# The head of the second expert stage moved into the last mixer block

## Chip, cores and metric

The kernel runs on one core of a Trainium2 chip. The metric is the time on the device in microseconds, the median of several executions. A profile is one further execution; its span, from the first to the last instruction, is a little shorter than its own time.

## The reference

2048 tokens of width 512 (16 tiles of 128) go through three residual stages.

```
x = x + 0.5 * ffn(layernorm(x))     # expert stage 1
x = x + mixer(layernorm(x))         # 8 groups of heads, 4 blocks of 512 tokens
x = x + 0.5 * ffn(layernorm(x))     # expert stage 2

ffn(x):  logits = x @ gate_w.T                  # 8 experts
         w, i = top_k(logits, 2); w = softmax(w)
         out = sum over the two of w * (x @ expert_w[i] + expert_b[i])
mixer(x): z, xBC, dt = split((x @ W_in + b_in) * mup)
         xBC = silu(causal convolution of 4 taps); scan of the state; y + D*x
         y * silu(z), RMS norm over each group of 256, @ W_out + b_out
```

Both expert stages share all weights. Layernorm has no weights of its own.

## The kernel before

The residual `xres` (16 tiles of 128x512, fp32) stays in SBUF throughout. Matmuls that need fp32 are done with a high and a low part of both operands: three products for one (`THREE`). The program has three blocks, one behind the other; at the end of each all engines meet.

Block 1 is expert stage 1 (`mix_*` with `mixes[0]`). It also writes the split expert weights to DRAM (`w_parts`, 16 MB), since the mixer needs their place in SBUF.

Block 2 is the mixer: 32 steps, group by group and in each group four blocks of 512 tokens. An object `At(g, k)` names a step, and `vector_block`, `scalar_block`, `tensor_block`, `pool_block` and `sync_block` write one step for each engine; a step works ahead on the next one. The last step `At(7, 3)` has none behind it. On PE its order is `inside_chunks` (L1061), `state_products` (L1074), `across_chunks` (L1091), `sum_squares` (L1099) and four times `out_tile` (L1116). DVE makes the chunk states (L1374, L1376), the gated y (`finish_y`, L1395, L1400), its low part (`split_y_lo`, L1308), the mean square (L1363), and adds each output tile into `xres` (`add_out`, L1386). ACT takes y and its squares (`take_y`, L1253, L1254). POOL adds the squares (L1450) and takes the root (L1456).

Block 3 is expert stage 2 (`mix_*` with `mixes[1]`), in this order:

- DVE takes the statistics of four tiles at a time (`norm_stats`, L339, L342), POOL the power (`norm_rstd`, L361), DVE normalises (`norm_apply`, L356) into `xn`, which holds 8 tiles; tiles 8 to 15 therefore wait for the store of the tiles in their place.
- SP stores each four tiles of `xn` to `xn_rows` in DRAM (L403), 1 MB each, and then loads the biases, broadcast to all partitions (L410).
- POOL issues the fetches of the split weights behind each power, two experts at a time (`fetch_expert`, L388): 16 transfers of 1 MB.
- PE turns each tile (`norm_turn`, L375: four transposes), ACT copies it out of its bank (L519), and PE makes the gate products (L436: eight matmuls of 8 columns).
- DVE chooses the two experts of each token, four tiles at a time (L597 to L609), and then makes from counts and ranks the table by which tokens are sorted into 39 tiles of one expert each (L613 to L663). PE helps with L451 to L461. Ahead of L637 DVE waits for all stores of `xn_rows`.
- The expert loop has 39 tiles: POOL gathers 128 rows (L558, an indirect DMA), PE turns them (L471), ACT and DVE split them (L533, L683), PE makes 12 matmuls (L480), DVE adds the bias (L692), POOL scatters the result to `pair_rows` (L552). Ahead of the loop PE waits for all weights.
- SP loads the pairs back (L418), DVE adds them with their gates (L714), SP stores the output (L425).

Each engine works its instructions in the order written; only semaphores order them against each other. POOL's fetches, gathers and scatters are issued by POOL, the stores and the other loads by SP. In front of the first gather PE's expert loop can't start: PE waits first for the gathered rows (`xg_in`) and for `xg_ready`, which DVE raises when the biases are in:

```
pe.wait_ge(m.xg_in[u], i * 16 + (m.xg_before + 16))
pe.wait_ge(m.xg_ready, m.at(SLOT_STEPS, i * U + u + 1))
```

Of the kernel before, what the change touches and what calls it, by code (L numbers as in the profile page):

```python
# [20 lines left out]
P = 128  # L21
F32 = mybir.dt.float32
# [9 lines left out]
D = 512  # L32
# [7 lines left out]
MAX_SLOT_TILES = 2 * NT + NE - 1  # L40
PAIR = 1
# [24 lines left out]
STEPS_PER_GROUP = NQ * CT * (TAPS - 2)  # L66

# [40 lines left out]
def build(nc, hidden, w_in, b_in, conv_w, conv_b, a_log, d_param, dt_bias, norm_w, w_out, b_out,  # L108
          mup, gate_w, expert_w, expert_b, out):
    ctx = ExitStack()  # L110
    with ctx:
# [56 lines left out]
        s_mix, s_last = sem("dve_mixer_step"), sem("dve_last_step")  # L168
# [49 lines left out]
        class Mix:  # L218
# [32 lines left out]
            def allocate(self, stack):  # L251

                def sb(name, shape, dt=F32, stack=stack):
                    return stack.enter_context(nc.sbuf_tensor(f"{self.name}_{name}", shape, dt))


                with ExitStack() as early:
                    self.w_raw = sb("w_raw", [P, NE * KD * D], F32, early)
                self.y_pick = self.w_raw[:, :].rearrange("p (j t d) -> p j t d", j=2, t=NT)
                w_lo = sb("w_lo", [P, NE * KD * D], F32R)  # L260
                self.w = [sb("w_hi", [P, NE * KD * D], F32R), w_lo]
                self.eb = sb("eb", [P, NE * D])

# [13 lines left out]


                with ExitStack() as early:
# [3 lines left out]
                    self.logits = sb("logits", [P, NT, NE], F32, early)  # L283
                    self.best = sb("best", [P, NT, 8], F32, early)
                    self.best_at = sb("best_at", [P, NT, 8], U32, early)
                    self.pick = sb("pick", [P, 2, NT], F32, early)
                    self.one_hot = sb("one_hot", [P, 2, NE, NT], F32, early)
                    self.sent = sb("sent", [P, NE, NT], F16, early)
                    self.cum = sb("cum", [P, NE, NT], F16, early)
                    self.rank = sb("rank", [P, NE, NT], F32, early)  # L290

                with ExitStack() as early:
                    self.hot_low = sb("hot_low", [P, 2 * NT, P], F16, early)
                    self.hot_tile = sb("hot_tile", [P, 2 * NT, MAX_SLOT_TILES], F16, early)
# [11 lines left out]
        all_stored = sem("all_stored")  # L306
        mid = Norm("mid")
# [6 lines left out]
        g_done, b_done, b_out_sb, ident4_made, no_steps_made, bank4_cleared = (  # L314
            sem("g_done"), sem("b_done"), sem("b_out_sb"), sem("ident4_made"), sem("no_steps_made"), sem("bank4_cleared"))
# [80 lines left out]
        def mix_sync(sp, m, last):  # L396
            nm = m.norm

            for q in range(NQ):
                for e in {0: (0, 1), 1: (2,), 2: (3, 4)}.get(q, ()) if m is mixes[0] else ():  # L400
                    load_expert(sp, m, e)
                sp.wait_ge(nm.xn_ready, nm.at(NT, (q + 1) * QT))
                sp.dma_start(xn_rows[q * BLK:(q + 1) * BLK, :].rearrange("(t p) d -> p t d", p=P), m.xn[:, q % 2, :, :]  # L403
                             ).then_inc(nm.stored[q % 2], 16)

            if m is mixes[0]:
                for e in range(5, NE):
                    load_expert(sp, m, e)
                sp.wait_ge(params_T, 1)
            sp.dma_start(m.eb[:], expert_b.rearrange("e d -> (e d)").partition_broadcast(P)).then_inc(bias_in, 16)  # L410
            if m is mixes[0]:
                keep_experts(sp, m)
# [7 lines left out]
            if last:  # L420

                ends = [QT, 2 * QT, 3 * QT] + list(range(3 * QT + 1, NT + 1))
                for a, e in zip([0] + ends, ends):
                    sp.wait_ge(m.picked, e)
                    sp.dma_start(out_rows[:, a:e, :], xres[:, a:e, :]).then_inc(all_stored, 16)  # L425
                sp.wait_ge(all_stored, 16 * len(ends))

        def mix_tensor(pe, m, after_ranks=None):
# [18 lines left out]
            gate(NT // PAIR - 1)  # L447
# [1474 lines left out]
```

## Time and profile before

| | |
|---|---|
| time, median of 3 runs | 1418.7 us (1416.38 to 1423.32) |
| profiled execution | 1423.64 us, span 1421.8 us, mean clock granted to TensorE 0.908 |
| busy: PE, DVE, ACT, POOL | 1180.3, 1039.2, 532.0, 331.0 us |
| block 1 | up to some 270 us |
| mixer, with its preparation | to 1178.7 us |
| block 3 up to its first expert matmul | 1179.07 to 1255.91 us |
| the 39 tiles of its loop | to 1379.55 us |
| load of pairs, last adds, output | to 1421.8 us |

Busy time adds what an engine's instructions took, and the clock is a share of 2.4 GHz: 0.50 is the lower of its two levels, 1.2 GHz. A row of a timeline merges instructions of one line; in brackets stands how long the engine had been idle and what released it.

### The profile page before, as it was taken

What the parts mean: (1) busy time and instruction counts of PE and PEld (TensorE: products, weight loads), DVE (VectorE), ACT (ScalarE), POOL (GpSimd) and SP (SyncE); (2) the same over time, 40 slices, a digit from 0 to 9 for tenths busy, and PEclk for the clock granted to TensorE, in tenths of its full rate; (3) what the DMA queues carried; (4) which work ended last, traced back from release to release, by engine and by line L of the source; (5) the groups of instructions that cost most, each with busy time, mean ns of one, the idle gap of its engine ahead of it and who ended that gap; (6) DMA issues with size and microseconds to landing.
All of it is one profiled execution on the core that took longest, in us unless ns stands there. A gap on an engine that the chain in (4) does not pass through costs nothing. (4 is left out here: it accounts for less than half of the span.)

```text
span 1421.8 us, 26048 instructions
## 1 busy us (share of the span) xinstructions
PE 1180.3 (83%) x7619; PEld 972.2 (68%) x7620; DVE 1039.2 (73%) x1632; ACT 532.0 (37%) x1200; POOL 331.0 (23%) x315
## 2 busy tenths in 40 slices
PE   5757993189579999999999899999999977589980
PEld 5646883167458777777777787777777767568870
DVE  6652334997778999899989889998898865533336
ACT  2401110156744545545444535454544431111110
POOL 1044661350011111111121111111111113046640
PEclk9999997599779999999999899999999985579995
DMA  9469446215572432543334325324434206934449
GB/s 358 178 265 402 166 162 219 93 45 178 150 212 78 119 89 70 120 110 70 111 88 101 87 70 129 86 72 114 107 76 114 62 1 266 384 112 164 164 136 354
DMA packets 111937, 209.17 MB, mean 147 GB/s; under 512 B 13710, under 2 KB 40954, under 8 KB 107542
## 3 DMA queue, kind: packets, MB, share of 16 engines
q1 hardware_dynamic: 96832, 150.86, 34.6%
q0 software_dynamic: 14784, 57.68, 11.4%
q8 instruction: 22, 0.36, 0.1%
q14 instruction: 21, 0.17, 0.0%
q10 hardware_dynamic: 278, 0.10, 0.0%
HBM read 145.67 MB, written 62.91 MB: 147 GB/s over the span
## 5 line engine op out<-in xcount | busy, mean ns | idle before, releaser
L1035 PE MATMUL bank<-xn_hi,w_hi 128*128 128x512 f32 x512 | 207.9, 406 | 12.8 <-DVE w_lo L1294 12.8
L1035 PE MATMUL bank<-xn_lo,w_hi 128*128 128x512 f32 x512 | 200.8, 392 | 0.0
L1035 PE MATMUL bank<-xn_hi,w_lo 128*128 128x512 f32 x512 | 200.8, 392 | 0.0
L1116 PE MATMUL bank<-wo_hi,y_both 128*128 128x512 f32 x512 | 178.0, 420 | 0.0
L692 DVE TENSOR_TENSOR mix_y_sb<-bank,mix_eb 128x512 f32<-128x512 f32 x78 | 53.9, 691 | 169.4 <-issue 97.6
L1312 DVE SCALAR_TENSOR_TENSOR x_c<-x_raw,par,x_c 128x512 f32<-128x512 f32 x192 | 168.5, 892 | 10.6
L1334 DVE TENSOR_TENSOR_SCAN wts<-a_flat,ident 128x512 f32<-128x512 f32 x128 | 152.3, 1211 | 4.7 <-DMA a_flat<-a_rows 4.7
L1450 POOL TENSOR_TENSOR z_c<-z_c 128x512 f32<-128x512 f32 x32 | 48.5, 1516 | 431.5 <-ACT z_c L1254 431.5
L533 ACT CAST mix_xg_T_hi<-bank 128x512 fp32r<-128x512 f32 x78 | 45.8, 587 | 259.9 <-PE bank L471 259.9
L480 PE MATMUL bank<-mix_w_hi,mix_xg_T_hi 128*128 x312 | 131.2, 421 | 11.4 <-issue 11.4
L1386 DVE SCALAR_TENSOR_TENSOR xres<-bank,rs_grp,xres 128x512 f32<-128x512 f32 x128 | 91.2, 745 | 48.7 <-PE bank L1116 25.6
L480 PE MATMUL bank<-mix_w_hi,mix_xg_T_lo 128*128 x312 | 124.2, 398 | 0.0
L480 PE MATMUL bank<-mix_w_lo,mix_xg_T_hi 128*128 x312 | 123.7, 396 | 0.0
L1035 PEld LDWEIGHTS bank<-xn_hi,w_hi 128*128 128x128 f32 x512 | 97.0, 189 | 38.1 <-DVE w_lo L1294 13.2
L1116 PEld LDWEIGHTS bank<-wo_hi,y_both 128*128 128x128 f32 x512 | 104.5, 204 | 22.6 <-DVE xres L1386 0.5
L558 POOL DMA_INDIRECT mix_xg<-xn_rows,mix_table x78 | 78.0, 1000 | 174.8 <-DVE mix_place L663 96.4
L1243 ACT ACTIVATE x_tok<-bank,dt_tok 128x64 f32<-128x64 f32 x512 | 108.6, 363 | 12.8 <-PE bank L1047 12.6
L1035 PEld LDWEIGHTS bank<-xn_hi,w_lo 128*128 128x128 f32 x512 | 96.8, 189 | 20.7
L1035 PEld LDWEIGHTS bank<-xn_lo,w_hi 128*128 128x128 f32 x512 | 97.1, 190 | 18.5
L1116 PE MATMUL bank<-wo_lo,y_both 128*128 128x512 f32 x256 | 105.5, 412 | 0.0
L552 POOL DMA_INDIRECT pair_rows<-mix_y_sb,mix_place x78 | 77.3, 991 | 60.2 <-DVE mix_y_sb L692 51.6
L1357 DVE TENSOR_TENSOR wts<-wts,g_in 128x1024 f32<-128x1024 f32 x64 | 77.5, 1211 | 4.8
(239 smaller groups left out, 2162.4 us busy)
## 6 DMA issues: line engine op xcount, KB each, us to landing
a_flat<-a_rows SPq DMA_DIRECT2D x128, 256.0 KB, 3.7
mix_w_raw<-pair_rows SPq DMA_DIRECT2D x16, 1024.0 KB, 12.9
w_raw<-in_L_attn_W_in_dram SPq DMA_DIRECT2D x36, 256.0 KB, 3.7
mix_w_raw<-in_L_ffn_expert_w_dram SPq DMA_DIRECT2D x8, 1024.0 KB, 11.6
xn_rows<-mix_xn SPq DMA_DIRECT2D x8, 1024.0 KB, 13.9
w_parts_hi<-mix_w_hi SPq DMA_DIRECT2D x8, 1024.0 KB, 19.4
w_parts_lo<-mix_w_lo SPq DMA_DIRECT2D x8, 1024.0 KB, 22.0
g_rows<-g_stage SPq DMA_DIRECT2D x16, 512.0 KB, 3.2
```

The lines of the kernel that those rows point to most:

```text
L480: last = nc.tensor.matmul(out_banks[u][:], m.xg_T[px][:, u, k, :], m.w[pw][:, ds(e * KD + k * D, D)], start=(k == 0 and n == 0), stop=(k = ...
L552: nc.gpsimd.indirect_dma_start(pair_rows[:, :], bass.IndirectOffsetOnAxis(m.place[:, n:n + 1], 0), m.y_sb[:, n % U, :], None).then_inc(m.y ...
L558: nc.gpsimd.indirect_dma_start(m.xg[:, n % U, :], None, xn_rows[:, :], bass.IndirectOffsetOnAxis(m.table[:, n:n + 1], 0)).then_inc(m.xg_in ...
L692: nc.vector.tensor_tensor(m.y_sb[:, u, :], out_banks[u][:], m.eb[:, ds(e, D)], ALU.add).then_inc(m.y_ready, 1)
L1035: last = nc.tensor.matmul(banks[i % 2][:], w_grp[pw][:, i, k, :], xn[px][:, k, b.tb * BLK:(b.tb + 1) * BLK], start=(k == 0 and n == 0), st ...
L1116: last = nc.tensor.matmul(out_banks_of[i][:], y_part[py][:, j, i * P:(i + 1) * P], wo[pw][:, j, :], start=(j == 0 and n == 0), stop=(j == ...
L1243: last = nc.scalar.activation(x_tok[:, c, h * HD:(h + 1) * HD], half_banks[c // 2][:, first:first + HD], ACT.Copy, scale=dt_tok[:, ds(b.gr ...
L1312: ins = nc.vector.scalar_tensor_tensor(dst, src[:, k:k + BLK], w[k], dst, ALU.mult, ALU.add)
L1334: nc.vector.tensor_tensor_scan(wts[:, c, :], a_rep[:, c, :], ident4[:], 0.0, ALU.mult, ALU.add).then_inc(scan_done, 1)
L1357: nc.vector.tensor_tensor(w, w, g, ALU.mult).then_inc(wts_ready, 1)
L1386: nc.vector.scalar_tensor_tensor(row, out_banks_of[i][:], rs_grp[:, b.par, i:i + 1], row, ALU.mult, ALU.add).then_inc(out_added, 1)
L1450: nc.gpsimd.tensor_tensor(z_c[:, b.par, 0, :], z_c[:, b.par, 0, :], z_c[:, b.par, 1, :], ALU.add).then_inc(sq_added, 1)
```

## The change

Blocks 2 and 3 become one. `tensor_block` and the others are written for the mixer's steps but the last; the last step, and the head of expert stage 2, are written anew in `last_tensor`, `last_scalar`, `last_vector`, `last_pool` and `last_sync`. The rest of the expert stage is cut out of `mix_*` into `expert_tensor`, `expert_scalar`, `expert_vector`, `expert_pool`, `choose`, `route` and `pick_up`, with the same instructions. Block 1 keeps its order.

In the last step:

- DVE takes the statistics of tiles 0 to 11 (whose residual was finished a step or more before) between the parts of the step, and those of tiles 12 to 15 each behind its last add. The negated mean is kept, and POOL multiplies it by the power, so that ACT can normalise tiles 0 to 11 with a scale and a bias; tiles 12 to 15 are normalised by DVE.
- `xn` has a place for all 16 tiles, and nothing waits for a store to reuse one.
- PE turns tiles 0 and 1 ahead of the output tiles, and makes output tile 0 ahead of the sums of squares. Gate 0 waits for the last add, since banks 0 and 1 now hold the logits of 12 and of 4 tiles; each further turn stands behind a gate. The output tiles go to banks 7, 6, 4, 7.
- DVE chooses for 12 tiles at once and then for 4. Its wait for the stores ahead of L637 is gone.
- POOL fetches experts 0 and 1 once the last input product of the mixer is made. The other six come behind all four stores: 6 and 7 at once, 2 and 3 behind the last turn, 4 and 5 behind the last gate. POOL's gathers follow.
- The weights of each expert lie side by side (`w_all`). SP raises `w_ready` as they come in, and PE waits in its loop only for the expert of its tile. The expert index is kept in units of 64 elements for this.

```
 def fetch_expert(pool, m, e):
     for p in range(2):
-        pool.dma_start(m.w[p][:, e * KD * D:(e + 1) * KD * D], w_parts[p][e * P:(e + 1) * P, :]).then_inc(w_back[e // 2], 16)
+        first = (2 * e + p) * KD * D
+        pool.dma_start(m.w_all[:, first:first + KD * D], w_parts[p][e * P:(e + 1) * P, :]).then_inc(w_back[e // 2], 16)
...
+def last_sync(sp, m):
+    nm = m.norm
+    for q in range(NQ):
+        if q < NQ - 1:
+            sp.wait_ge(nm.xn_ready, nm.at(NT, (q + 1) * QT))
+        else:
+            sp.wait_ge(last_xn_ready, QT)
+        sp.dma_start(xn_rows[q * BLK:(q + 1) * BLK, :]..., m.xn[:, q, :, :]).then_inc(nm.stored[q % 2], 16)
+    sp.wait_ge(out_added, BLOCKS * QT)
+    sp.dma_start(m.eb[:], expert_b...partition_broadcast(P)).then_inc(bias_in, 16)
+    for n in range(NE // 2):
+        sp.wait_ge(w_back[n], 64)
+        sp.sem_inc(w_ready, 2 * UNIT)
+    pick_up(sp, m)
...
 def expert(i, u):
...
+    e = pe.value_load(m.emap_i[0:1, ds(i * U + u, 1)], min_val=0, max_val=(NE - 1) * UNIT)
+    if m is mixes[1]:
+        pe.wait_ge(w_ready, e + 1)
...
-        for n in range(NE // 2):
-            pe.wait_ge(w_back[n], 64)
...
+def head_turn(pe, t):
+    if t < HEAD:
+        pe.wait_ge(nm.xn_ready, nm.at(NT, t + 1))
+    else:
+        pe.wait_ge(last_xn_ready, t - HEAD + 1)
+    if t >= 2:
+        pe.wait_ge(nm.xt_ready, nm.at(NT, t - 1))
+    (four transposes into banks[2 + t % 2]; turned + 1)
+
+def head_gate(pe, t):
+    pe.wait_ge(nm.xt_ready, nm.at(NT, t + 1))
+    if t == 0:
+        pe.wait_ge(out_added, end.count(QT))
+    (gate products of tile t into banks[t // HEAD]; xt_used + 1)
+
+def last_tensor(pe):
+    inside_chunks(pe, end)
+    state_products(pe, end)
+    across_chunks(pe, end)
+    head_turn(pe, 0)
+    head_turn(pe, 1)
+    out_tile(pe, end, 0)
+    sum_squares(pe, end)
+    for i in range(1, QT):
+        out_tile(pe, end, i)
+    for t in range(HEAD):                 # HEAD is 12
+        head_gate(pe, t)
+        if t + 2 < HEAD:
+            head_turn(pe, t + 2)
+    for t in range(HEAD, NT + 2):
+        if t < NT:
+            head_turn(pe, t)
+        if t >= HEAD + 2:
+            head_gate(pe, t - 2)
+    expert_tensor(pe, mx)
+
+def last_scalar(act):
+    head_apply(act, 0)
+    head_apply(act, 1)
+    take_y(act, end)
+    for t in range(HEAD):
+        head_keep(act, t)                 # bank to xt, behind turn t and gate t - 2
+        if t + 2 < HEAD:
+            head_apply(act, t + 2)        # normalises tile t + 2
+    for t in range(HEAD, NT):
+        head_keep(act, t)
+    expert_scalar(act, mx)
+
+def last_vector(dve, st):
+    add_out(dve, end.plus(-1), QT - 1)
+    dve.wait_ge(out_added, end.count(QT))
+    for t in range(QT):
+        head_stats(dve, st, t)
+    for c in range(QT - 1):
+        chunk_state(dve, end, c)
+    head_means(dve, st, 0, QT)
+    finish_y(dve, end)
+    for t in range(QT, QT + 2):
+        head_stats(dve, st, t)
+    split_y_lo(dve, end)
+    for t in range(QT + 2, HEAD):
+        head_stats(dve, st, t)
+    mean_square(dve, end)
+    head_means(dve, st, QT, HEAD)
+    for i in range(QT):
+        add_out(dve, end, i)
+        dve.wait_ge(out_added, end.count(QT, i + 1))
+        head_stats(dve, st, HEAD + i)
+    head_means(dve, st, HEAD, NT)
...
+    dve.wait_ge(nm.rstd_ready, nm.at(NQ, 3))
+    (normalises tiles 12 to 15; last_xn_ready + 1 each)
+    choose(dve, st, mx, 0, HEAD, banks[0])
+    choose(dve, st, mx, HEAD, NT, banks[1])
+    route(dve, st, mx)
+    expert_vector(dve, st, mx)
+
+def last_pool(pool):
+    pool.wait_ge(w_kept, 32 * NE)
+    pool.wait_ge(in_done, BLOCKS * IN_TILES)
+    fetch_expert(pool, mx, 0)
+    fetch_expert(pool, mx, 1)
+    head_rstd(pool, 1, 0, QT)
+    add_squares(pool, end)
+    root(pool, end)
+    head_rstd(pool, 2, QT, HEAD)
+    head_rstd(pool, 3, HEAD, NT)
+    for h in range(2):
+        pool.wait_ge(nm.stored[h], nm.at(8 * NQ, 8 * NQ))
+    pool.wait_ge(out_added, BLOCKS * QT)
+    fetch_expert(pool, mx, 6)
+    fetch_expert(pool, mx, 7)
+    pool.wait_ge(nm.turned, nm.at(NT, NT))
+    fetch_expert(pool, mx, 2)
+    fetch_expert(pool, mx, 3)
+    pool.wait_ge(nm.xt_used, nm.at(NT // PAIR, NT // PAIR))
+    fetch_expert(pool, mx, 4)
+    fetch_expert(pool, mx, 5)
+    expert_pool(pool, mx)
```

## Rows read from the trace of the kernel before

**Rows 1.** Chain of waits, 1050 to 1422 us: start, length, what.

```profile
1192.06 24.53 DMA xn_rows<-mix_xn
...
1218.66 19.61 DMA xn_rows<-mix_xn
...
1387.24 7.75 DMA mix_w_raw<-pair_rows
```

**Rows 2.** Timeline of PE, 1150 to 1262 us: start, length, line, operation, tiles, count.

```profile
1168.01 1.86 PE L1099 MATMUL bank<-ones,z_c 128*128 128x1 f32 x8 [6.55 <-POOL z_c L1450]
...
1190.29 1.71 PE L436 MATMUL bank<-gw_T,mix_xt 128*128 128x8 f32 x8
1191.86 1.09 PE L375 MATMUL bank<-ident,mix_xn 128*128 128x128 f32 x4
1192.74 1.71 PE L436 MATMUL bank<-gw_T,mix_xt 128*128 128x8 f32 x8
...
1225.59 3.42 PE L436 MATMUL bank<-gw_T,mix_xt 128*128 128x8 f32 x16
...
1252.38 1.11 PE L471 MATMUL bank<-ident,mix_xg 128*128 128x128 f32 x4 [5.08 <-DMA mix_xg<-xn_rows,mix_table]
```

**Rows 3.** Stretches: busy PE, PEld, DVE, ACT, POOL, then clock, DMA share, GB/s.

```profile
1132.00:1182.00 50.00, 38.55 (x285) 30.73 (x284) 35.20 (x54) 12.86 (x30) 5.36 (x5) 0.90 0.01 1
...
1180.00:1185.00 5.00, 0.00 (x0) 0.00 (x0) 4.90 (x17) 0.00 (x0) 2.59 (x4) 0.69 0.04 5
...
1187.00:1236.00 49.00, 39.36 (x191) 38.59 (x190) 22.06 (x115) 10.88 (x18) 8.94 (x15) 0.50 1.06 409
...
1300.00:1350.00 50.00, 50.00 (x250) 41.28 (x249) 20.61 (x32) 9.39 (x16) 30.78 (x32) 1.00 0.49 163
```

**Rows 4.** DMA issues, 1050 to 1422 us: count, size, median us to landing.

```profile
mix_w_hi<-w_parts_hi POOLq DMA_DIRECT2D x8, 1024.0 KB, 21.5
...
xn_rows<-mix_xn SPq DMA_DIRECT2D x4, 1024.0 KB, 21.0
...
mix_eb<-in_L_ffn_expert_b_dram SPq DMA_DIRECT2D x1, 2048.0 KB, 24.0
```

**Rows 5.** Timeline of DVE, 1132 to 1258 us.

```profile
1156.27 2.06 DVE L1386 SCALAR_TENSOR_TENSOR xres<-bank,rs_grp,xres 128x512 f32<-128x512 f32 x3
1159.57 1.33 DVE L1376 SCALAR_TENSOR_TENSOR state<-state,e_ring,bank 128x128 f32<-128x128 f32 x3 [1.24 <-PE bank L1074]
...
1165.61 1.23 DVE L1308 TENSOR_TENSOR y_both<-x_c,y_both 128x1024 fp32r<-128x1024 f32 x1 [1.33 <-ACT y_both L1253]
...
1177.96 0.75 DVE L1386 SCALAR_TENSOR_TENSOR xres<-bank,rs_grp,xres 128x512 f32<-128x512 f32 x1 [0.61 <-PE bank L1116]
...
1179.71 1.86 DVE L339 BATCH_NORM_STATS2 stats<-xres 128x6 f32<-128x512 f32 x3
...
1238.39 0.19 DVE L637 CAST mix_slot_part<-mix_slot_part_i 128x64 f16<-128x64 uint32 x1 [3.50 <-DMA xn_rows<-mix_xn]
...
1247.90 0.18 DVE L660 TENSOR_SCALAR mix_table<-mix_taken 128x39 uint32<-128x39 f32 x1
```

**Rows 6.** Timeline of POOL, 1132 to 1258 us.

```profile
1182.41 1.01 POOL L361 TENSOR_TENSOR rstd<-var_eps,minus_half 128x4 f32<-128x4 f32 x1 [11.03 <-DVE var_eps L346]
...
1248.97 1.05 POOL L558 DMA_INDIRECT mix_xg<-xn_rows,mix_table  x1 [50.59 <-DVE mix_place L663]
```

**Rows 7.** Timeline of ACT, 1132 to 1258 us.

```profile
1139.70 0.77 ACT L1223 ACTIVATE x_c<-bank,par 128x512 f32<-128x512 f32 x1
...
1197.90 0.59 ACT L519 COPY mix_xt<-bank 128x512 f32<-128x512 f32 x1 [1.87 <-PE bank L375]
```

**Rows 8.** Line 388, its eight high parts: first and last start, then landing of all.

```profile
L388 POOL DMA_DIRECT2D mix_w_hi<-w_parts_hi x8: 537/572/668, 1183.4 to 1197.3; - x8
...
DMA to landing us min/median/max: 5.4/23.5/39.9
```

**Rows 9.** Timeline of PE in expert stage 1, 96 to 99 us.

```profile
97.53 0.49 PE L480 MATMUL bank<-mix_w_hi,mix_xg_T_hi 128*128 x1 [0.84 <-issue]
```

More of the change, by code:

```diff
@@ L249, in at, with weights, tables @@
                 return self.turn * per + n
[L251 to L262, printed above, removed]
+            def weights(self, part, e, k):
+                if self.turn == 0:
+                    return self.w[part][:, ds(e * (KD * D // UNIT) + k * D, D)]
+                return self.w_all[:, ds(e * (2 * KD * D // UNIT) + (part * KD + k) * D, D)]
+            def tables(self, sb):
                 self.slot_part_i = sb("slot_part_i", [P, 2, 2, NT], U32)
@@ L394, in keep_experts, with pick_up @@
                     sp.dma_start(w_parts[p][e * P:(e + 1) * P, :], m.w[p][:, e * KD * D:(e + 1) * KD * D].bitcast(F32)).then_inc(w_kept, 16)
[L396 to L412, printed above, removed]
+        def pick_up(sp, m):
             for u in range(U):
@@ L612, in mix_vector, with route @@
+        def route(dve, st, m):
+            nm = m.norm
             st.wait()
@@ L1528, in sync_block @@
                 load_wo(sp, nxt)
+        phase.close()
+        phase = ExitStack()
+        mx = mixes[1]
+        mx.allocate_last(phase)
+        HEAD = NT - QT
+        end = At(NG - 1, NQ - 1)
+        end_banks = (banks[7], banks[6], banks[4], banks[7])
+        def head_turn(pe, t):
+            nm = mx.norm
+            if t < HEAD:
[4 more added lines that the diff above has]
+                pe.wait_ge(nm.xt_ready, nm.at(NT, t - 1))
+            for k in range(KD):
+                last = nc.tensor.transpose(banks[2 + t % 2][:, k * P:(k + 1) * P], mx.xn[:, t // QT, t % QT, k * P:(k + 1) * P], ident[:])
+            last.then_inc(nm.turned, 1)
@@ new lines, in last_scalar, with head_stats, head_means @@
+        def last_scalar(act):
[9 more added lines that the diff above has]
+            expert_scalar(act, mx)
+        def head_stats(dve, st, t):
+            st.did(nc.vector.bn_stats(mx.head_stats[:, t, :], xres[:, t, :]))
+        def head_means(dve, st, first, last):
+            tiles = slice(first, last)
+            st.wait()
+            for t in range(first, last):
+                st.did(nc.vector.bn_aggr(mx.head_mean_var[:, t, :], mx.head_stats[:, t, :]))
+            st.wait()
+            st.did(nc.vector.tensor_scalar(mean[:, tiles], mx.head_mean_var[:, tiles, 0], -1.0, None, ALU.mult))
+            st.then(nc.vector.tensor_scalar(var_eps[:, tiles], mx.head_mean_var[:, tiles, 1], EPS, None, ALU.add))
+            dve.sem_inc(mx.norm.var_ready, 1)
@@ L1679, in _ @@
             st = Steps(dve, s_mix)
[L1680 removed]
+            st.then(nc.vector.memset(no_steps[:], 0.0))
             def norm_lo(q):
@@ L1817, in _ @@
                     pool_block(pool, At(g, k))
-            for k in range(1, NQ):
+            for k in range(1, NQ - 1):
                 pool_block(pool, At(NG - 1, k))
+            last_pool(pool)
         @block2.tensor
```

288 lines of the change are left out of this document (182 added, 106 removed).

## The prediction, made before the result was known

> **What bounds the kernel now.** I read the slices of the page first: they show a trough of PE between the mixer and the expert loop in which the DMA engines are nearly full. Then the chain of waits, in order of time [rows 1]: behind the mixer it passes through the norm of the head, waits 24.53 us and 19.61 us for stores of normalised rows (L403), then runs DVE's table, a gather, PE's first turn of a gathered tile at 1252.38 [rows 2], and from there PE alone. So the point to watch is that first turn, T. After T the expert loop is full of PE (50.00 of 50 us [rows 3]), and what follows its end is transfers and DVE, which the diff leaves as they are: 1421.8 - 1252.4 = 169.4 us. I carry them over.
>
> Between 1187 and 1236 the engines move 409 GB/s at a share of 1.06, while in the mixer's last 50 us they move 1 GB/s [rows 3]. The load is 16 fetches of expert weights and 4 stores of 1024 KB, and a bias load of 2048 KB [rows 4], 23.1 MB in all, or 56 us at 409 GB/s. The stores share the engines with the fetches and so take 21.0 us in the median [rows 4]. That is why the head lasts 73 us although DVE has little work in it.
>
> **Part 1, the last mixer block.** Four statistics (0.62 us each by [rows 5], 2.5 us) go ahead of the chunk states. These now start at 1159.57, but DVE is free at 1158.33 [rows 5], so they and y behind them are late by 1158.33 + 2.5 - 1159.57 = 1.3 us. The means fit into DVE's wait for PE's y. POOL's power, 1.01 us [rows 6], and a multiply taken as long let ACT normalise tiles 0 and 1 just before y is ready. A normalise on ACT isn't in the trace; L1223 of that shape takes 0.77 us and the copy L519 0.59 us [rows 7]. Those are its bounds; I take 0.6, since it reads no bank. About half of the 1.2 us for two sticks out over y, so ACT's copy of y is late by 1.9 us in all, and the low part of y (L1308) ends at 1168.7 instead of 1166.84 [rows 5]. PE no longer puts the sums of squares in front but an output tile; the sum of work is the same, 9.9 us from 1168.01 [rows 2] to the last add's start at 1177.96 [rows 5], now from 1168.7 to 1178.6. The further statistics lie in DVE's idle time (it is busy 35.20 of 50 us [rows 3]); the four of the last tiles follow the adds. The last add ends near 1179.5 instead of 1178.7. This part costs 0.8 us, between 0 and 3 us.
>
> **Part 2, turns and gates.** In the diff, gate 0 waits for the last add, so only turns 0 and 1 and the normalising of tiles 0 to 3 truly stand in the block. The other 14 turns and 16 gates follow 1179.6. One pair costs 2.45 us (1190.29 to 1192.74 [rows 2]): 0.88 for the turn, 1.57 for the gate. ACT's two operations per tile, 1.2 us, hide below that. They run at clock 0.50 with PE busy 39.36 of 49 us [rows 3]. Behind the dense output tiles the clock is at its high level, and before it fell at 1181.9 (0.69 in 1180 to 1185 [rows 3]), 4 us after the last of them. The same 4 us from 1178.6 leave 3 us of the new loop at 2.4 GHz, where a pair takes about half, 1.3 us (then ACT's two operations bound it as well): 2.3 pairs instead of 1.2, a gain of 2.6 us. How long the level holds is one case only, so I take 2 (0 to 4). Turn 9 stands behind 8 pairs: 1179.6 + 19.6 - 2 = 1197.2; ACT's copy and apply of tile 11 add 1.3: the third store is issued at 1198.6 and the fourth, ready since 1184, right behind. All gates are done at 1179.6 + 16 x 1.57 + 14 x 0.88 - 2 = 1215.0.
>
> The Trainium skill, TensorE: Matmul & The Clock Gate (Part 1: The HAM clock gate), says the gate opens with how busy the PE has been; by a plain reading this loop, which never idles, would keep 2.4 GHz. The 0.50 beside full PE slices speaks against it here; the result that it would give is rival C.
>
> **Part 3, the transfers.** Experts 0 and 1 (four fetches) now go out once the last input tile is made, around 1154, into the empty engines: 4.2 MB leave the trough. The stores of blocks 0 and 1 fall into free engines too. But POOL waits for all four stores before it issues the other 12 fetches. Two 1024 KB transfers that meet nothing take 7.75 us (1387.24 on the chain [rows 1]); so the stores are in at 1206.4. The fetches of experts 2 to 5 wait for turn 15 (about 1210) and gate 15 (1215), while four fetches, 10 us of transfer, are under way, so the engines don't run dry. The bias load comes on SP's queue behind the stores. 12 x 1.049 + 2.1 = 14.7 MB at 409 GB/s take 35.9 us; with the first issue partly uncovered, 0.7 us, this ends at 1243.0. By the Trainium skill, DMA: Bandwidth & Descriptors (Anatomy of one DMA), a transfer takes 2.0 us and the bytes over 436 GB/s; an estimate by it for the end is 1242.1, against 1243.0 by the row; the forecast would be 0.9 us lower.
>
> **Part 4, table and gather.** From the last gate (1229.01) to DVE's table (1248.1) stand 19.1 us, of which 3.50 are a wait for a store that the diff drops on DVE [rows 2, 5]; so 15.6 us. Choosing for 12 tiles at once ends before the last gate. The table is there at 1215.0 + 15.6 = 1230.6 and the first gather is issued at 1231.5 (0.9 us as at 1248.97 [rows 6]). It is then behind the twelve fetches, on the same queue. The 16 fetches of before were issued within 14.5 us and landed 5.4 to 39.9 us after their issue [rows 8], the shape of a queue that works off in order. So I let the gather land last: T = 1243.0 + 0.8 = 1243.8 (a gather is a quarter of a fetch, 0.65 us). What is late next is thus the weights, not the table; 12 us of DVE's head start are lost.
>
> **Part 5, small edits.** PE's loop gets a wait for its expert's weights against a register, 39 times; behind it are queued PE's 12 matmuls, and for those wait DVE's add and the scatter. The weights are all in before the first gather, so it never waits; its own issue is unseen in the trace. Bounds are 0 and the 0.84 us of [rows 9] a tile; PE's queue runs ahead of twelve matmuls, so I take 0, the nearer row being the full loop of [rows 3]. The unit of 64 in the expert index swaps one register multiply for another. The end of a program block goes and is inside the sum. SP's four added waits for weights stand behind the bias load and before nothing that is due until the loop ends.
>
> **Sum.** 1243.8 - 1252.4 = -8.6 us. The profiled execution took 1423.64 (span 1421.8); it becomes 1415.0. It lay 4.9 above the median 1418.7, so for the median I forecast 1410.1. Faster or slower by 0.5% is 7.1 us, about what a measurement can tell from no change: below 1411.6 is faster, above 1425.8 slower.
>
> **Rivals.** A, the main case: the fetches keep the engines until 1243 (0.58). With the clock 2, landing 3, part 1 by 2 us either way it spans 1405.5 to 1415.
> B, the gather isn't held by the fetches (0.14). Then T = 1231.5 + 3.5 and perhaps 1 us of contention = 1236, and the time 1418.7 - 16.4 = 1402.3. For: stores and fetches do mix at present, 21.0 us for a store. Against: fetches and gathers are issued by one engine, and the fetches landed as in a line [rows 8].
> The Trainium skill, DMA: Bandwidth & Descriptors, gives POOL's transfers one queue (SWDGE vs HWDGE vs iDMA) whose descriptors start in order (Two DMAs through the same engine are not ordered); by that rule A holds over B, 1410.1 and not 1402.3, and the landing times of [rows 8] agree.
> C, the clock stays high through turns and gates (0.06): a pair costs 1.3 us, turn 9 is done at 1190, the stores are in at 1199, the weights at 1236: 1403. Against: clock 0.50 in the same mixture for 40 us [rows 3].
> D, no gain to speak of (0.11): the stores land late, since turn and apply pass between three engines for each tile, or the fetches run below 409 GB/s; another 4 to 8 us: 1414 to 1419.
> E, slower (0.11): PE's loop is the bound after T, and the wait against a register costs each tile. The place is PE's queue in all 39 tiles; it decides from 8.6/39 = 0.22 us each, and 0.5 us each gives 1410.1 + 19.5 = 1429.6. For: in the first expert loop a gap of 0.84 us stands before a tile's products where PE's queue could not run ahead [rows 9]. Against: in the second loop PE is full, 50.00 of 50 us [rows 3], despite a value load per tile.
>
> **Numbers.** Predicted 1410.1. The range reaches from B's lower side, 1401.5, to D's middle, 1417. Faster: 0.7 of A, all of B and C, 0.61. Same: the rest of A, D and a fifth of E, 0.30. Slower: four fifths of E, 0.09, as its price has no row.
>
> **What would show it.** Last add at 1179 to 1181; turn 9 near 1197; stores of 5 to 8 us; DMA full from about 1206 to 1243 with the table made 12 us before the first gathered tile; gather landing times of over 10 us; then tiles of 3.2 us. A first turn at 1236 is B; clock 1.00 behind 1185 is C; tiles above 3.4 us are E.

## The result, and the profile after

| | before | after |
|---|---|---|
| time, median | 1421.0 us (1416.4 to 1425.7, 4 runs) | 1399.0 us (1397.3 to 1402.8, 4 runs) |
| profiled execution; its span; mean clock | 1423.6; 1421.8; 0.908 | 1400.0; 1398.3; 0.919 |

The ratio is 0.9859, with a 95% interval of 0.9834 to 0.9883: faster, by 22.0 us between the medians, or 1.4%. (With a fourth run the median of before is 1421.0 us and no longer 1418.7.) Two later measurements of the same kernel gave 0.9885 [0.9851, 0.9919] and 0.9864 [0.9841, 0.9887]. The prediction was wrong: it had the direction and named the mechanism that sets the end, but 1410.1 us is 11 us too late, and its range ended at 1401.5.

In the kernel after, the lines are: turns L1612, gates L1622, output tiles L1181, ACT's normalise L1652, SP's stores L467, POOL's fetches L427 and gathers L612, DVE's table L725, the first turn of a gathered tile L527. The timeline of PE after (start, length, line, operation, tiles, count, idle before):

```profile
1158.58 1.97 PE L1612 MATMUL bank<-ident,mix_xn 128*128 128x128 f32 x8 [2.07 <-ACT mix_xn L1652]
1161.94 0.80 PE L1181 MATMUL bank<-wo_hi,y_both 128*128 128x512 f32 x1 [1.39 <-DVE y_both L1373]
...
1169.58 0.39 PE L1181 MATMUL bank<-wo_hi,y_both 128*128 128x512 f32 x1
1169.81 0.95 PE L1622 MATMUL bank<-gw_T,mix_xt 128*128 128x8 f32 x8
1170.61 0.63 PE L1612 MATMUL bank<-ident,mix_xn 128*128 128x128 f32 x4
1171.09 0.96 PE L1622 MATMUL bank<-gw_T,mix_xt 128*128 128x8 f32 x8
...
1178.31 0.83 PE L1612 MATMUL bank<-ident,mix_xn 128*128 128x128 f32 x4
1178.93 1.72 PE L1622 MATMUL bank<-gw_T,mix_xt 128*128 128x8 f32 x8
1180.50 1.09 PE L1612 MATMUL bank<-ident,mix_xn 128*128 128x128 f32 x4
...
1194.76 5.13 PE L1622 MATMUL bank<-gw_T,mix_xt 128*128 128x8 f32 x24
...
1227.18 1.97 PE L527 MATMUL bank<-ident,mix_xg 128*128 128x128 f32 x8 [12.47 <-DMA mix_xg<-xn_rows,mix_table]
```

Read it beside [rows 2]. The first gate, at 1169.81, carries no wait in brackets: it starts as the last output tile ends. A gate and a turn together take 1.28 us up to 1178.9, and 2.45 us, as in [rows 2], behind it. The last row is T, now 1227.18 instead of 1252.38.

DVE after, around the last add, and at the table:

```profile
1171.54 0.73 DVE L1451 SCALAR_TENSOR_TENSOR xres<-bank,rs_grp,xres 128x512 f32<-128x512 f32 x1
...
1199.92 0.19 DVE L660 COPY mix_logits<-bank 128x32 f32<-128x32 f32 x1 [6.18 <-PE bank L1622]
...
1215.32 0.18 DVE L725 TENSOR_SCALAR mix_table<-mix_taken 128x39 uint32<-128x39 f32 x1
```

The last add ends at 1172.27, 2.5 us behind the first gate's start. From the last logits to the table stand 15.6 us, then 11.7 us until T.

POOL after:

```profile
1147.33 0.67 POOL L427 DMA_DIRECT2D mix_w_all<-w_parts_hi  x1
...
1157.48 0.20 POOL L1731 TENSOR_TENSOR var_eps<-mean,rstd 128x4 f32<-128x4 f32 x1
...
1191.84 0.60 POOL L427 DMA_DIRECT2D mix_w_all<-w_parts_hi  x1 [17.00 <-issue]
...
1201.74 0.57 POOL L427 DMA_DIRECT2D mix_w_all<-w_parts_lo  x1
1215.78 1.07 POOL L612 DMA_INDIRECT mix_xg<-xn_rows,mix_table  x1 [13.48 <-DVE mix_table L725]
```

Four fetches go out from 1147.33, twelve between 1191.84 and 1202.3, and the first gather at 1215.78. The stretches of after, with the columns of [rows 3]:

```profile
1132.00:1182.00 50.00, 44.55 (x313) 38.56 (x311) 39.91 (x79) 26.13 (x51) 11.25 (x13) 0.86 0.34 127
1170.00:1179.00 9.00, 9.00 (x84) 9.00 (x84) 5.56 (x17) 7.71 (x12) 1.01 (x1) 0.98 0.18 70
1179.00:1184.00 5.00, 5.00 (x27) 5.00 (x26) 0.00 (x0) 2.59 (x4) 0.00 (x0) 0.50 0.27 98
...
1205.00:1225.00 20.00, 4.28 (x32) 3.20 (x32) 11.40 (x26) 0.00 (x0) 3.00 (x3) 0.50 1.09 420
1250.00:1350.00 100.00, 100.00 (x498) 82.50 (x497) 39.93 (x62) 18.09 (x32) 59.74 (x61) 1.00 0.49 161
```

The mixer's end now carries 127 GB/s where it carried 1 [rows 3]. PE is fully busy in both the second and the third row, at clock 0.98 and then 0.50. The DMA engines are full ahead of T, at 420 GB/s, and the expert loop is full of PE. The DMA issues from 1100 us on (count, size, median us to landing), and the chain of waits:

```profile
mix_w_all<-w_parts_hi POOLq DMA_DIRECT2D x8, 1024.0 KB, 12.0
...
xn_rows<-mix_xn SPq DMA_DIRECT2D x4, 1024.0 KB, 5.0
mix_eb<-in_L_ffn_expert_b_dram SPq DMA_DIRECT2D x1, 2048.0 KB, 11.8
```

```profile
1215.78 11.35 DMA mix_xg<-xn_rows,mix_table
1227.18 1.98 PE bank L527 x8
```

A store lands in 5.0 us instead of 21.0 in the median [rows 4]. The two long waits for stores of [rows 1] are gone from the chain, and the longest wait left in the head is that for the first gather, 11.35 us.

**Where the 22 us come from.** The mixer's steps don't end at the same time in each execution (the mean granted clock was 0.908 in one profile of before and 0.914 in another): the stretch ahead of the change gave 6.4 us of the profiled pair's 23.5, and in the second profile of the kernel before it ended 9.1 us earlier than in the first. I therefore count from one instruction in the mixer that both kernels have, POOL's adding of the squares in the last step but one (L1450, after L1515; at 1147.03 before, 1140.65 after). All columns but the last are us from there; each row is one profiled execution:

| kernel | last output tile ends | gate 0 starts | first slow gate | last gate ends | last store issued | first late fetch | table | T | T to end |
|---|---|---|---|---|---|---|---|---|---|
| before | 30.9 | 40.6 | all | 82.0 | 72.0 | (36.3) | 101.1 | 105.4 | 169.4 |
| before again | 31.4 | 41.1 | all | 82.5 | 72.5 | (36.8) | 101.5 | 105.8 | 169.6 |
| predicted | 31.6 | 32.6 | 35.6 | 68.0 | 51.6 | 59.4 | 83.6 | 96.8 | 169.4 |
| after | 29.3 | 29.2 | 38.3 | 59.2 | 43.2 | 51.2 | 74.9 | 86.5 | 171.1 |
| after again | 29.8 | 29.6 | 42.8 | 56.4 | 42.3 | 50.2 | 72.0 | 85.8 | 170.4 |
| after, third | 29.8 | 29.6 | 42.7 | 53.2 | 42.5 | 50.1 | 69.0 | 86.5 | 170.4 |
| gate waits for adds | 29.4 | 31.9 | 34.5 | 67.6 | 51.5 | 59.3 | 83.2 | 95.0 | 170.5 |
| experts 0, 1 late | 29.8 | 29.6 | 42.7 | 53.2 | 42.3 | 50.3 | 69.1 | 96.5 | 170.5 |
| fetches by SP | 29.7 | 29.6 | 42.7 | 53.2 | 42.3 | 49.5 | 68.8 | 77.2 | 169.1 |
| fetches by SP, second | 29.7 | 29.6 | 42.7 | 53.2 | 42.3 | 49.5 | 68.8 | 77.4 | 169.2 |
| 6, 7 ahead of stores' wait | 29.7 | 29.6 | 42.7 | 53.2 | 42.3 | 34.5; 57.8 | 68.8 | 82.9 | 169.6 |
| both of these | 29.3 | 29.1 | 38.2 | 59.2 | 43.3 | 34.1; 57.1 | 74.8 | 82.6 | 169.3 |
| one wait for weights | 29.5 | 29.3 | 42.6 | 56.2 | 42.0 | 49.8 | 71.7 | 86.1 | 169.1 |
| break filled | 31.5 | 33.6 | 42.8 | 63.8 | 47.8 | 55.6 | 79.4 | 92.0 | 171.2 |
| clock held | 29.7 | 29.6 | never | 56.4 | 45.8 | 53.7 | 72.2 | 89.9 | 169.8 |

T is earlier by 19.3 us (mean of three profiles after against two before), and what follows it is 1.1 us longer: 18 us net. The three ratios, times 1420, give 16 to 20 us. Two edits that are undone one by one below cost about 8.7 us (the wait of gate 0) and 10.2 us (the early fetches) of T against that mean. Together that is near the whole 19.3, but whether the two add, and what putting the stores ahead of the fetches is worth by itself, no run shows.

### The profile page after: what moved, and what is told of

The parts are those of the page before. It is cut to its first block, busy times and chain, and to the rows that moved or that the text cites. A ratio compares the mean times of both kernels' runs of the same rounds, so it can differ in the third digit from the quotient of the medians.

```text
span 1398.3 us, 26066 instructions
## 1 busy us (share of the span) xinstructions
PE 1168.8 (84%) x7619; PEld 961.4 (69%) x7620; DVE 1029.1 (74%) x1608; ACT 539.4 (39%) x1212; POOL 330.0 (24%) x316
## 3 DMA queue, kind: packets, MB, share of 16 engines
q1 hardware_dynamic: 96832, 150.86, 35.9%
q0 software_dynamic: 14784, 57.68, 11.7%
## 4 chain that ended last, share of the span: by engine, by line
PE 38%; DVE 26%; issue 9%; DMA 3%; ACT 2%; DVEq 1%; POOL 1%; SPq 1%; ACTq 0%; POOLq 0%
PE bank L1181 10%; DVE x_c L1377 10%; PE bank L538 8%; PE bank L1096 5%; PE bank L1122 3%; DVE x_c L1460 3%; PE bank L1108 2%; PE bank L1059 2%; PE bank L1152 2%; DVE xres L775 2%; DVE wts L1399 1%; PE bank L1622 1%; PE bank L527 1%; DVE wts L1422 1%; DVE xres L1451 1%
## 5 line engine op out<-in xcount | busy, mean ns | idle before, releaser
L1181 PE MATMUL bank<-wo_hi,y_both 128*128 128x512 f32 x512 | 176.7, 417 | 1.4 <-DVE y_both L1373 1.4
L589 ACT CAST mix_xg_T_hi<-bank 128x512 fp32r<-128x512 f32 x78 | 45.8, 587 | 264.6 <-PE bank L527 264.6
L1515 POOL TENSOR_TENSOR z_c<-z_c 128x512 f32<-128x512 f32 x32 | 48.7, 1521 | 419.7 <-ACT z_c L1319 419.7
L1181 PEld LDWEIGHTS bank<-wo_hi,y_both 128*128 128x128 f32 x512 | 103.3, 202 | 23.7 <-DVE y_both L1373 1.8
L612 POOL DMA_INDIRECT mix_xg<-xn_rows,mix_table x78 | 78.0, 1000 | 147.1 <-PE bank L527 85.6
L1096 PEld LDWEIGHTS bank<-xn_hi,w_lo 128*128 128x128 f32 x512 | 96.8, 189 | 20.8
L1181 PE MATMUL bank<-wo_lo,y_both 128*128 128x512 f32 x256 | 104.8, 409 | 0.0
L538 PE MATMUL bank<-mix_w_all,mix_xg_T_hi 128*128 x312 | 102.2, 409 | 1.6 <-DVE mix_xg_T_lo L744 1.6
L606 POOL DMA_INDIRECT pair_rows<-mix_y_sb,mix_place x78 | 77.2, 990 | 59.6 <-DVE mix_y_sb L753 51.6
L1508 POOL TENSOR_TENSOR c_ring<-c_ring,e_ring 128x512 f32<-128x512 f32 x32 | 41.7, 1302 | 145.8 <-DMA e_ring<-e_rows 145.8
L538 PE MATMUL bank<-mix_w_hi,mix_xg_T_hi 128*128 x156 | 65.7, 421 | 9.5 <-issue 9.4
## 6 DMA issues: line engine op xcount, KB each, us to landing
mix_w_raw<-in_L_ffn_expert_w_dram SPq DMA_DIRECT2D x8, 1024.0 KB, 11.7
```

What stands on the lines that cost most here:

```text
L538: last = nc.tensor.matmul(out_banks[u][:], m.xg_T[px][:, u, k, :], m.weights(pw, e, k), start=(k == 0 and n == 0), stop=(k == KD - 1 and n ...
L606: nc.gpsimd.indirect_dma_start(pair_rows[:, :], bass.IndirectOffsetOnAxis(m.place[:, n:n + 1], 0), m.y_sb[:, n % U, :], None).then_inc(m.y ...
L612: nc.gpsimd.indirect_dma_start(m.xg[:, n % U, :], None, xn_rows[:, :], bass.IndirectOffsetOnAxis(m.table[:, n:n + 1], 0)).then_inc(m.xg_in ...
L1096: last = nc.tensor.matmul(banks[i % 2][:], w_grp[pw][:, i, k, :], xn[px][:, k, b.tb * BLK:(b.tb + 1) * BLK], start=(k == 0 and n == 0), st ...
L1181: last = nc.tensor.matmul(out_bank(b, i)[:], y_part[py][:, j, i * P:(i + 1) * P], wo[pw][:, j, :], start=(j == 0 and n == 0), stop=(j == C ...
L1515: nc.gpsimd.tensor_tensor(z_c[:, b.par, 0, :], z_c[:, b.par, 0, :], z_c[:, b.par, 1, :], ALU.add).then_inc(sq_added, 1)
```

## The experiments

My theory after the result: gate 0 doesn't wait for the last adds, the turns and gates therefore begin earlier and keep the high clock longer, the stores go out some 8 us earlier, and the fetches behind them, on the queue of the gathers, set T. First both kernels once more, as they are.

> The kernel before, profiled a second time. The two profiles of the change differ by 6.4 us ahead of the last mixer step, in code that the change does not touch. If that is the luck of one execution (the granted clock falls for a few microseconds at different steps), this profile's steps lie within some 5 us either way of the first one's, and the head, from the last mixer step's first add to the first gathered tile, again takes 96 us. If it is a real gain of the change, this profile agrees with the first to 1 us at the last step.

Measured: ratio 0.9997 [0.9978, 1.0016], with T to end within 0.2 us of the first profile. The last step came 9.1 us earlier, more than the 5 us expected, so the 6.4 us ahead of the change are within what two executions of one kernel differ by.

> The changed kernel, profiled a second time. Head of 77 us again (from the first add at the last step to the first turn of a gathered tile), if the gain sits there; time 1.3 to 1.5% below before. If the 6.4 us ahead of the last step are the change's, they are there again.

Measured: ratio 0.9885 [0.9851, 0.9919]. The clock held 13.2 us of gates instead of 9.1, and the last gate ended 2.8 us earlier, but the first late fetch only 1.0 us, and T 0.8 us. A third measurement for the later kernels:

> The changed kernel a third time, to compare with sp_queue_2 on one chip. First gathered tile at 85.7 to 86.6 us whatever the clock does to the last gates, since the twelve fetches take 35.3 us from their first issue and stand ahead of it.

Measured: 1400.6 us, 0.9864 [0.9841, 0.9887], T at 86.5 with the table at 69.0. In the three profiles the table moves by 5.9 us and T by 0.8: the table doesn't set T. Here the first gather, issued early, took 17.25 us to land (chain of waits, then timeline of PE):

```profile
1209.82 17.25 DMA mix_xg<-xn_rows,mix_table
```

```profile
1183.31 3.42 PE L1622 MATMUL bank<-gw_T,mix_xt 128*128 128x8 f32 x16
1186.58 2.95 PE L1612 MATMUL bank<-ident,mix_xn 128*128 128x128 f32 x12
1189.32 1.05 PE L1622 MATMUL bank<-gw_T,mix_xt 128*128 128x8 f32 x8
```

In this profile the clock fell at 42.7 and came back near 48.7, behind three turns in a row: the gate at 1189.32 takes 1.05 us again. Five of the profiles in the table show that return, and in them the last gate ends at 53.2; without it, it ends at 56.2 to 59.2 where no break stands ahead of the gates and nothing is added to them.

**Gate 0 waits for the last adds.** This is the kernel that the prediction had read out of the diff.

```
-                pe.wait_ge(out_added, end.count(QT))
+                pe.wait_ge(out_added, end.count(QT, QT))
```

> The changed kernel with gate 0 waiting for the four adds of the last step, as the prediction read it; in the change it waits only for those of the step before. Theory 1 (the misread wait alone): the loop of turns and gates starts 2.4 us later, everything behind it 2.4 us. Theory 2 (the clock holds until a moment that the dense output tiles set, so every microsecond at 2.4 GHz that is lost has to be done again at 1.2 GHz): 4 to 5 us later. Theory 3 (the break in PE lets the clock fall some 4 us behind the last output tile as in the kernel before): 8 to 9 us later, and the granted clock is 0.50 from about 1174 on in the time of the changed kernel.

Measured: 1412.4 us, 0.9929 [0.9899, 0.9960]. Timeline of PE of this kernel:

```profile
1175.25 0.39 PE L1181 MATMUL bank<-wo_hi,y_both 128*128 128x512 f32 x1
1178.07 1.03 PE L1622 MATMUL bank<-gw_T,mix_xt 128*128 128x8 f32 x8 [2.43 <-DVE xres L1451]
...
1179.43 0.96 PE L1622 MATMUL bank<-gw_T,mix_xt 128*128 128x8 f32 x8
...
1180.71 1.55 PE L1622 MATMUL bank<-gw_T,mix_xt 128*128 128x8 f32 x8
1182.11 1.09 PE L1612 MATMUL bank<-ident,mix_xn 128*128 128x128 f32 x4
```

Now the bracket is there: 2.43 us for DVE's add. The clock falls 5.1 us behind the last output tile (2.6 us behind gate 0), the first late fetch goes out at 59.3 where the prediction had 59.4, and T is 10.4 us earlier than before; 8.6 had been forecast. The median is 8.0 us below the 1420.4 of the kernel before. Putting this one wait in loses 8.4 us of T against the first profile of the changed kernel, 8.7 against the mean of the three, as Theory 3 had it. It is the step that failed.

**What the wait cost: a break, or only a later start.** Ten dense products, whose result nobody reads, fill the break of the same kernel:

```
+            for n in range(10):
+                nc.tensor.matmul(banks[5][:], y_part[HI][:, n % CT, 0:P], wo[HI][:, n % CT, :], start=True, stop=True)
             for t in range(HEAD):
                 head_gate(pe, t)
```

> Gate 0 waits for the last add as in gate_waits_adds, but PE fills the break with ten dense products of 512 columns (2.3 us) into a bank that nobody reads. Times are from POOL's sum of squares of the last step but one. If it was the break that let the clock fall early, the clock now holds as in the changed kernel (some 9 to 13 us behind the last output tile): first gathered tile near 88 to 89 us instead of 95. If the fall has nothing to do with the break, it stays at 95.

```profile
1170.77 1.70 PE L1160 MATMUL bank<-ones,z_c 128*128 128x1 f32 x8
1172.33 0.77 PE L1181 MATMUL bank<-wo_hi,y_both 128*128 128x512 f32 x1
...
1177.86 2.43 PE L1637 MATMUL bank<-wo_hi,y_both 128*128 128x512 f32 x10
1180.12 0.95 PE L1622 MATMUL bank<-gw_T,mix_xt 128*128 128x8 f32 x8
...
1188.63 0.95 PE L1612 MATMUL bank<-ident,mix_xn 128*128 128x128 f32 x4
1189.37 1.71 PE L1622 MATMUL bank<-gw_T,mix_xt 128*128 128x8 f32 x8
```

In this timeline of PE the clock holds through 9.25 us of gates instead of 2.6. But the kernel is no faster (1411.4 us, 0.9924 [0.9890, 0.9958]), and T came only 3.0 us earlier, at 92.0, between the two values expected. Gate 0 comes 1.7 us later. The fillers alone don't do that: in this execution the output tiles ran longer at the low clock (first row: 1.70 us for the sums of squares, 1.12 in the kernel that waits) and ended 2.1 us later, and the fillers follow them. The clock held longer, then, but the gain expected from it did not come. And the comparison isn't clean: the clock rose some 4 us later here, and the fillers add dense work besides closing the break. What the break itself does to the clock is read from the kernel that waits against the changed one, which differ in one wait: the fall comes 5.1 us behind the last output tile in one profile of the first, 9.0 or 13 in the three of the second.

**Keep the clock high through all gates.** The changed kernel with four more transposes behind each gate:

```
             last.then_inc(nm.xt_used, 1)
+            for k in range(4):
+                nc.tensor.transpose(banks[5][:, k * P:(k + 1) * P], ident[:], ident[:])
```

> The changed kernel with four more transposes of the identity behind each gate, into a bank that nobody reads: a pair costs 1.75 us at 2.4 GHz instead of 1.28, but dense work is more than half of it. If the mixture of the loop is what lets the clock fall in the changed kernel, it holds through all 16 gates here: last gate at 56 us (59.2 and 51.9 in the two profiles of the changed kernel), first gathered tile 2 us later than there (third store behind a longer pair) and a steadier time. If the clock falls all the same, a pair costs 3.3 us at 1.2 GHz and the last gate comes at 65 us or later.

Its timeline of PE, with L1626 as the added transposes:

```profile
1192.72 0.60 PE L1612 MATMUL bank<-ident,mix_xn 128*128 128x128 f32 x4
1193.16 0.96 PE L1622 MATMUL bank<-gw_T,mix_xt 128*128 128x8 f32 x8
1193.97 0.63 PE L1626 MATMUL bank<-ident 128*128 128x128 f32 x4
1194.44 0.96 PE L1622 MATMUL bank<-gw_T,mix_xt 128*128 128x8 f32 x8
```

A gate still takes 0.96 us some 24 us into the loop: with this mixture the clock never fell. The added work cost what it gave: last gate at 56.4, late fetches at 53.7, T at 89.9, and 1401.9 us (0.9883 [0.9855, 0.9910]) against 1400.6 for the changed kernel beside it.

**Experts 0 and 1 fetched late.** The changed kernel with the four early fetches moved right ahead of those of expert 6:

```
-            fetch_expert(pool, mx, 0)
-            fetch_expert(pool, mx, 1)
             head_rstd(pool, 1, 0, QT)
...
             pool.wait_ge(out_added, BLOCKS * QT)
+            fetch_expert(pool, mx, 0)
+            fetch_expert(pool, mx, 1)
             fetch_expert(pool, mx, 6)
```

> The changed kernel with the fetches of experts 0 and 1 not in the last mixer step but ahead of those of 6 and 7, behind the stores. If the weights in front of the gathers are the bound, 4.2 MB at 420 GB/s add 10 us: first gathered tile 10 us later. If the table is the bound (rival B), less than 1 us.

Measured: 1412.4 us, 0.9963 [0.9923, 1.0003]. From its chain of waits:

```profile
1213.66 27.00 DMA mix_xg<-xn_rows,mix_table
```

The table was ready as early as ever (69.1), and the first gather, issued 0.3 us behind it, landed 27.00 us later. T moved by 10.0 us, for 4.2 MB more behind the stores. So the transfers ahead of the gather set T, not the table; without the early fetches most of the change's gain is gone.

**The late fetches on SP's queue.** Does the gather wait for the engines or for its own queue? SP issues the same twelve fetches, behind the same waits; POOL keeps those of experts 0 and 1. (`fetch_expert_sp` is `fetch_expert` issued by SP, with the destination read as fp32.)

```
 (last_sync, behind the bias load)
+            for h in range(2):
+                sp.wait_ge(nm.stored[h], nm.at(8 * NQ, 8 * NQ))
+            fetch_expert_sp(sp, m, 6)
+            fetch_expert_sp(sp, m, 7)
+            sp.wait_ge(nm.turned, nm.at(NT, NT))
+            fetch_expert_sp(sp, m, 2)
...
 (last_pool)
-            fetch_expert(pool, mx, 6)
...
-            fetch_expert(pool, mx, 5)
             expert_pool(pool, mx)
```

> The changed kernel with the twelve late fetches issued by SP, behind the bias load and the same waits, not by POOL. Same bytes at the same moments, but the gathers are then alone on POOL's queue. If a gather has to land behind the fetches because they are ahead of it on its queue (case A), the first gathered tile comes 3 to 6 us behind the table, so about 6 us earlier than in the changed kernel, and the time falls by 4 to 6 us, since the first tiles share the engines with the rest of the fetches. If the engines' load alone holds the gather, nothing moves (within 1 us).

> The kernel of sp_queue again, for its time beside the changed kernel on one chip: 4 to 8 us below the changed kernel. Its first profile had the clock high nearly through the gates; by chance this one may have the table up to 6 us later, and the first gathered tile follows the table by 8 us, so at 77 to 83 us.

The chain of waits of the first of these, its timeline of PE and that of SP:

```profile
1209.48 8.25 DMA mix_xg<-xn_rows,mix_table
```

```profile
1215.53 1.12 PE L542 MATMUL bank<-ident,mix_xg 128*128 128x128 f32 x4 [9.15 <-DMA mix_xg<-xn_rows,mix_table]
```

```profile
1187.89 0.33 SPq L432 DMA_DIRECT2D mix_w_all<-w_parts_hi  x1
...
1195.11 4.34 SPq L432 DMA_DIRECT2D mix_w_all<-w_parts_lo  x1
```

With the fetches issued at the same point (49.5 against 50.2), T falls from 86 to 77.2, and to 77.4 in the second measurement. The time from table to T is 8.4 us instead of 11.7 to 17.6. So most of the gather's delay is its place in POOL's queue, as the main case had it. The loop doesn't need all the weights at its start: in the first profile the engines still move 410 GB/s from T to 1220 us and 413 to 1225, and T to end is no longer for it. The rest is contention, as the engines are still full: the chain runs through the second gather, here as before, and that took 8.25 us against 3.50. The medians are 1397.7 us (0.9827 [0.9806, 0.9848]) and 1399.0 (0.9848 [0.9823, 0.9872]); the second is 1.6 us below the changed kernel on the same chip, with overlapping intervals. The two profiled executions were 1386.3 and 1384.6 us, each the lowest of its kernel. The profiles show 9 us and the medians don't; that stays open.

The Trainium skill, DMA: Bandwidth & Descriptors (Issuing engines are not separate DMA queues), says that issuing from several engines saves only the sequencer's time, as all transfers run on the same 16 engines. For the bytes that holds here; for the gather it does not: in both profiles T came 9 us earlier with the same bytes, and the measurement decides. The same page of the Trainium skill (SWDGE vs HWDGE vs iDMA) lets each engine take turns between POOL's queue and SP's, and with that agrees a landing of 8.25 us, between 3.50 us with nothing in the way and 27.00 us behind a full queue.

**Experts 6 and 7 ahead of the wait for the stores.**

```
-            for h in range(2):
-                pool.wait_ge(nm.stored[h], nm.at(8 * NQ, 8 * NQ))
             pool.wait_ge(out_added, BLOCKS * QT)
             fetch_expert(pool, mx, 6)
             fetch_expert(pool, mx, 7)
+            for h in range(2):
+                pool.wait_ge(nm.stored[h], nm.at(8 * NQ, 8 * NQ))
```

> The changed kernel with POOL's fetches of experts 6 and 7 ahead of its wait for the stores; their place in SBUF is free from the last add on. The engines are idle there. If the fetches are the bound, 4.2 MB less stand behind the stores: 8 to 10 us, cut off by the table, which is then the bound with the gather 3 to 4 us behind it: T 8 us earlier, time 8 us less. Rival: the fetches slow the stores by as much as in the kernel before, and the gain is 3 us or less.

Measured: 1401.5 us, 0.9862 [0.9842, 0.9882]. Its DMA issues, from 1100 us on:

```profile
xn_rows<-mix_xn SPq DMA_DIRECT2D x4, 1024.0 KB, 14.5
mix_eb<-in_L_ffn_expert_b_dram SPq DMA_DIRECT2D x1, 2048.0 KB, 19.9
```

The fetches went out 16 us earlier, but the stores beside them took 14.5 us in the median instead of 5, and the next fetches, of expert 2, came at 57.8 instead of 52 to 55. T is 3 to 4 us earlier in the profile, the time no lower: the slower stores take back most of what the early start gives. Both edits together:

> Both edits: experts 6 and 7 fetched by POOL at the last add, experts 2 to 5 by SP behind the stores. The table is the bound for T in either case: 8 to 9 us below the changed kernel, no more than 1 us better than the earlier fetch alone. If each edit were to count by itself, 14 us.

Measured: 1394.1 us, 0.9822 [0.9798, 0.9847], the lowest median of all, though the edge of its interval overlaps those of the changed kernel. T is 82.6, later than with SP alone: here the table came at 74.8, and T 7.8 us behind it.

**One wait for all weights ahead of PE's loop.**

```
-                if m is mixes[1]:
-                    pe.wait_ge(w_ready, e + 1)
...
+            else:
+                pe.wait_ge(w_ready, NE * UNIT)
```

> The changed kernel without the wait for its expert's weights in front of each of the 39 tiles; PE waits once, ahead of the loop, for all weights. Case E of the prediction (the wait against a register costs each tile): 39 times 0.1 to 0.5 us, 4 to 20 us less. If PE's queue hides it: within 1 us of the changed kernel; the stretch from the first gathered tile to the end, 170.4 to 171.1 us in the changed kernel against 169.5 before, would lose at most 1 us.

Measured: 1402.6 us, 0.9859 [0.9828, 0.9890]; T to end 169.1 us instead of 170.4 to 171.1. But the kernels with the fetches on SP have the wait per tile too, and 169.1 and 169.2. The 39 waits cost at most 1 to 2 us in all, and nothing that the times show. What makes the end 1.1 us longer after the change stays open.

## Why the prediction was wrong

**Part 2 failed, in its first sentence.** "Gate 0 waits for the last add" is a misreading, and the section on the change above repeats it: `end.count(QT)` is the number of adds of all steps before the last; for the last add of the last step it would be `end.count(QT, QT)`. Gate 0 therefore waits for adds long done. The definition of `count` says this, and the trace of before couldn't. The error has two halves that belong together. Gate 0 starts at 29.2 instead of 32.6; against the kernel that does wait it is 2.7 us. And without the break PE passes straight from dense products into gates, and the clock held for 9.1 to 13.2 us there, not 3: at 9.1 us, some 6.5 us more at 1.28 us a pair instead of 2.45 are worth 6.5 x (2.45 / 1.28 - 1) = 5.9 us. The sum, 8.6 us, is close to what the stores (43.2 instead of 51.6) and the first late fetch (51.2 instead of 59.4) show. I had given the clock 2 us, "0 to 4", and taken 3 us of high level from [rows 3]: true behind a break, as the kernel with the wait shows (2.6 us), and not without one.

**Part 1** came out nearly right by luck, as errors cancel. ACT's normalise takes 0.76 to 0.82 us, outside the bounds of 0.59 to 0.77 at its upper end, where I took 0.6 (first row); POOL's multiply 0.20 us where I took 1.01 (POOL above). The low part of y is 1.4 us late instead of 1.9. The output tiles made up for it: the last add ends at 31.6, as before (31.7), instead of 0.8 later, inside 0 to 3. ACT's rows:

```profile
1157.71 1.52 ACT L1652 ACTIVATE mix_xn<-xres,var_eps,rstd 128x512 f32<-128x512 f32 x2 [10.01 <-POOL var_eps L1731]
...
1161.85 0.82 ACT L1652 ACTIVATE mix_xn<-xres,var_eps,rstd 128x512 f32<-128x512 f32 x1
```

**Part 3** held in its mechanism, and its durations carry the argument. From the last store's issue to the first fetch behind it passed 8.0 us (7.75 taken from [rows 1]). From that fetch to T it was 35.3, 35.5 and 36.4 us in the three profiles where the prediction had 35.9 + 0.7 + 0.8 = 37.4. In the first profile the engines moved 14.7 MB in that time, the bytes forecast, at 415 GB/s instead of 409, and nothing came on top of them; the two small terms, 0.7 and 0.8, are most of the difference. So of T's error of 10.3 us, 8.2 stand ahead of the first late fetch (Part 2) and 2.1 behind it.

**Part 4** held: 15.6 us from the last gate to the table, as worked out, and the table 11.7 us ahead of T. The transfers are late, not the table. The main case, A, was the mechanism, with the start of its fetches 8 us too late; B (the gather isn't held) is ruled out by the 27.00 us and by the kernel with SP's queue. C (the clock stays high throughout, 1403) didn't happen either, but a part of it did, in each profile, and that is what the range lacked; it had a chance of 0.06 and no half-way case. The reason against it, clock 0.50 in the same mixture before [rows 3], shows only that this loop didn't raise the clock there, not that it lowers it at once.

**Part 5 and rival E**: no cost that can be measured; PE is busy 100.00 of 100 us in the loop. D fell too: the stores landed sooner, not later.

In sum the forecast gave 8.6 us, and the kernel that it described gained 10.4 us of T and 8.0 us of the median. The real one gained 19.3 us of T.

## What to carry to other kernels

When a gain hangs on when an engine starts, work out the number that its wait compares with, by the definition of the counter and for the step at hand; one missing argument was worth nearly half of this change. Where transfers fill the trough ahead of a loop, ask what the last of them stands behind in its own queue: a small gather behind large fetches waits for all of them, and large fetches beside stores delay the stores that later fetches wait for. A break in TensorE between a dense stretch and a sparse one can cost the clock of the sparse one as well, so price it by both.

## What the runs showed of the hardware that I had not expected

- The same loop of gates and turns runs at either level of the clock. Entered at 0.50 it stayed there, before, through all its gates [rows 3]. Entered at 2.4 GHz without a break it held 9.1 us (two profiles) or about 13 us (seven); with a break of 2.43 us ahead of it, 2.6 us; with four identity transposes more per gate, all 27 us. In five of the seven the clock came back at the loop's end, behind three turns in a row. The Trainium skill, TensorE: Matmul & The Clock Gate (Part 1: The HAM clock gate), has activity release the throttle and idleness restore it. In the trace of after the clock also fell without idleness, from 0.98 to 0.50 between two stretches with PE busy 9.00 of 9.00 us and 5.00 of 5.00.
- A plain gather landed in 3.50 us before, in 8.25 us beside a full SP queue, 11.35 to 17.25 us behind what was left of twelve fetches on its own queue, and 27.00 us behind what was left of sixteen.
- A store of 1024 KB takes, in the median of four, 5.0 us with no fetches beside it, 14.5 us beside four and 21.0 us beside sixteen.
- POOL takes 1.03 us for a power of 128x4 elements and 0.20 us for a multiply of the same shape.
